# Up products of the feed-forward block: chosen steps in place of an even spread

## The edit

The even spread put a piece into steps 1, 2, 4, 5, 7, 8, 10, 11, 13, 14, 15, 17, 18, 20, 21, 23, 24, 26, 27, 29, 30 and 31. The changed kernel takes a list instead. The steps that have half an output are 7, 9, 11, ... 31. The value transposes of head 4 move from step 17 to step 16 (the others stay at 1, 8 and 24). All engines place their part of a piece by the same function, so all move together; the work is the same.

```diff
-        U_PIECES = 2 * HC
+        UP_STEPS = (1, 2, 3, 4, 5, 6, 8, 10, 12, 13, 14, 16, 18, 20, 21, 22, 24, 26, 27, 28, 29, 30)
+        assert len(UP_STEPS) == 2 * HC
...
         def values_step(h):
-            return 4 * h + (h % 4 == 0)
+            return 4 * h + (h == 0)
...
         def pieces(n):
-            if n < 0 or n >= S_TILES:
-                return range(0)
-            return range(U_PIECES * n // S_TILES, U_PIECES * (n + 1) // S_TILES)
+            return range(UP_STEPS.index(n), UP_STEPS.index(n) + 1) if n in UP_STEPS else range(0)
```

## The computation

```
# x, ctx: (4, 512, 512) float32; hidden size of the feed-forward block: 1365
x = x + attention(layernorm(x), Wq, bq, Wk, bk, Wv, bv, Wo, bo)      # 16 heads
x = x + gamma * cross(layernorm(x), ctx, ctx)                        # 8 heads of 64 rows
x = x + ffn(layernorm(x), w1, w3, w2)

def cross(q, k, v):      # per row b and head: q, k, v are 64 x 512
    sm = softmax(einsum("dq,dl->ql", q, k) / 8)                      # 512 x 512
    return einsum("ql,dl->dq", sm, v)

def ffn(x, w1, w3, w2):  # w1, w3, w2 rounded to three values times a mean
    h1, h3 = x @ w1q.T, x @ w3q.T                                    # 512 x 1365 each
    return (silu(h1) * h3) @ w2q.T
```

## Baseline

| | |
|---|---|
| time, median of 3 runs | 1157.07 us |
| profiled execution: its time | 1157.29 us |
| profiled execution: its span | 1155.5 us |
| granted TensorE clock, mean | 1.00 |
| busy, share of the span: PE / DVE / ACT / POOL | 97% / 65% / 47% / 41% |
| chain that ended last: PE / DVE / ACT / issue | 84% / 8% / 4% / 3% |
| L749 maximum of a score tile, DVE, mean | 685 ns |
| L669 exponential, ACT, mean | 687 ns |

### One profiled run, no edit

One profiled execution on the slowest core, in us unless ns is written; L12 is line 12 of the kernel. 1 busy time (PEld: TensorE's weight loads), 2 busy tenths in 40 slices (PEclk: granted clock), 3 DMA queues, 4 the chain that ended last, 5 costly groups with the idle time before them and its releaser, 6 DMA issues.

```text
span 1155.5 us, 15845 instructions
## 1 busy us (share of the span) xinstructions
PE 1116.3 (97%) x5816; PEld 938.2 (81%) x5816; DVE 749.4 (65%) x1376; ACT 543.0 (47%) x1129; POOL 468.6 (41%) x412
## 2 busy tenths in 40 slices
PE   4999999999999999999999999999999999999998
PEld 4888888878888878888888878778787878787886
DVE  6555547787757678765425344689867876887532
ACT  2455673324142366577415223177627762775130
POOL 1222326441332275664344030066517751775131
PEclk9999999999999999999999999999999999999999
DMA  7456544534334633312631022361024111410000
GB/s 237 134 183 182 172 167 150 170 122 168 124 123 129 192 91 127 93 37 90 236 109 40 34 98 52 140 189 47 2 81 129 47 47 46 120 46 1 38 1 36
DMA packets 54375, 122.19 MB, mean 106 GB/s; under 512 B 10025, under 2 KB 10025, under 8 KB 52250
## 3 DMA queue, kind: packets, MB, share of 16 engines
q1 hardware_dynamic: 54298, 121.18, 32.2%
HBM read 103.32 MB, written 17.84 MB: 105 GB/s over the span
## 4 chain that ended last, share of the span: by engine, by line
PE 84%; DVE 8%; ACT 4%; issue 3%; POOL 1%; DMA 0%; POOLq 0%; DVEq 0%; SPq 0%
PE bank L158 18%; PE bank L159 18%; PE bank L160 18%; PE bank L565 6%; PE bank L566 6%; PE bank L525 4%; PE bank L580 4%; PE bank L581 4%; PE bank L547 2%; PE bank L548 2%; PE bank L535 2%; PE bank L536 2%; POOL wal L1979 1%; DVE x1d L733 1%; DVE xmx L749 1%
## 5 line engine op out<-in xcount | busy, mean ns | idle before, releaser
L565 PE MATMUL bank<-x3h,w 128*128 128x512 f32 (+2 forms) x364 | 142.8, 395 | 1.5 <-DVE x3l L836 1.3
L566 PE MATMUL bank<-x3l,w 128*128 128x512 f32 (+2 forms) x364 | 139.8, 386 | 0.0
L1407 ACT ACTIVATE yh<-bank 128x512 fp32r<-128x512 f32 x64 | 38.1, 599 | 211.7 <-PE bank L160 211.7
L1979 POOL TENSOR_TENSOR wal<-raw_a,wah 128x512 fp32r<-128x512 f32 x44 | 60.6, 1405 | 116.8 <-ACT wah L1429 116.7
L158 PE MATMUL bank<-wah,gh 128*128 128x512 f32 x256 | 104.0, 406 | 2.8 <-POOL wal L1979 1.3
L917 POOL TENSOR_SCALAR pe_x<-pe_x,xri,gam 128x512 f32<-128x512 f32 x96 | 75.0, 782 | 72.2 <-DVE xri L753 69.4
L1984 POOL TENSOR_TENSOR wbl<-raw_b,wbh 128x512 fp32r<-128x512 f32 x64 | 88.1, 1401 | 36.0 <-ACT wbh L1449 35.7
L158 PE MATMUL bank<-yh,rh 128*128 128x512 f32 x256 | 100.2, 392 | 2.5 <-DVE xacc L1839 2.5
L1675 DVE TENSOR_TENSOR yl<-bank,yh 128x512 fp32r<-128x512 f32 x64 | 44.0, 691 | 88.1 <-ACT yh L1407 88.1
L158 PE MATMUL bank<-wah,ph 128*128 128x512 f32 x256 | 100.4, 392 | 0.3 <-POOL wal L1979 0.3
L159 PE MATMUL bank<-wal,gh 128*128 128x512 f32 x256 | 100.2, 391 | 0.0
(11 more groups left out here) (172 smaller groups left out, 3023.2 us busy)
## 6 DMA issues: line engine op xcount, KB each, us to landing
raw_a<-in_wk SPq DMA_DIRECT2D x8, 1024.0 KB, 5.5
raw_b<-in_wq SPq DMA_DIRECT2D x8, 1024.0 KB, 5.2
raw_a<-in_wo SPq DMA_DIRECT2D x8, 1024.0 KB, 5.1
raw_b<-in_wvt SPq DMA_DIRECT2D x8, 1024.0 KB, 4.9
ternary_scratch<-wraw SPq DMA_DIRECT2D x24, 341.2 KB, 3.0
x1d<-x_scratch SPq DMA_DIRECT2D x48, 128.0 KB, 3.0
kd<-in_ctx SPq DMA_DIRECT2D x48, 128.0 KB, 3.0
w<-ternary_scratch SPq DMA_DIRECT2D x2, 2730.0 KB, 10.8
```

The costliest lines, as they stand in the source:

```text
L565: pe.matmul(u_bank[w][0:m, cols], lhs, x3h[:, c, cols], start=c == 0, stop=False)
L566: mm = pe.matmul(u_bank[w][0:m, cols], lhs, x3l[:, c, cols], start=False, stop=c == CK - 1)
L1979: pool.tensor_tensor(wal[:, c, :], raw_a[:, c, :], wah[:, c, :].bitcast(F32), ALU.subtract).then_inc(s["wal_pool"], 1)
```

## On the chip

New time over old: 1.0056, so slower.

The changed kernel takes 1163.59 us (4 runs, 1162.6 to 1164.26) beside 1157.13 us for the kernel before (4 runs): 1.0056 times as long, 95% interval 1.0039 to 1.0073, so 6.5 us slower. The prediction was 1152.0 us.

What follows compares the result with a forecast made beforehand. The prediction took TensorE to bound turns 1 to 3, with VectorE close behind, and summed 1157.1 - 3.6 - 1.6 = 1151.9 us; it predicted 1152.0 us, range 1147.5 to 1156.5 us.

Steps and rivals of the forecast that it cites:

- TensorE bounds the turns, with VectorE close behind: Turns 1 to 3: in 30 us TensorE is busy 28.4 to 29.2 us, VectorE 25.3 to 27.9 us.
- The wait of the score matmul of step 4 goes: Start of each turn: step 3's new 1.9 us piece exceeds the longest wait, 1.4 us; 1.2 us a turn, 3.6 us won.
- A quarter of the other waits comes back: Turns 1 to 3: of the other 7 us of TensorE waits, 1.6 us won by filling steps such as 12, 16, 22.
- The longest waits stand at the start of a turn: Turn starts: maximum (0.69 us), exponential (0.79 us), then step 4's score matmul; longest wait 1.4 us.
- The move to step 16 makes a second place like step 8: Step 16: head 4's value tile and a query head fall together on VectorE, as in step 8; no size given.
- The strongest way to a slower time: Light steps around step 16: two 1.5 us waits a turn, 9 us against 5.2 us won, 1161 us; slower: 0.11.

## Review

### Why the prediction was wrong

The main cause of the slower time is the move of head 4's value transposes to step 16, in the company of the new list of steps for the up products: with that move alone undone the kernel took 1159.06 us in place of 1163.59 us, 1.0007 times the kernel before. In step 16 VectorE also normalises a query head (line 733). The value tile in front of it made VectorE wait 1.5 us for ScalarE and then set line 733 beside GpSimd's 1.29 us operation on the key, where it took 1.53 us in place of 0.53 us. Every maximum behind it was late, and with it the exponential that frees a score bank, so TensorE waited in steps 18 to 20. Steps 16 to 19 lost 5.2 us over the three turns, and 1.1 us with the move undone. With line 733 put ahead of the value tile, and everything else as changed, the kernel took 1159.47 us; with only the overlap with GpSimd taken away, 1160.98 us. The list of steps matters to it as the cover: with the even spread, the same move cost 1.3 us.

Here and below a loss or a win of some steps is the difference in the starts of their score matmuls between the two kernels, with 1.87 us taken off for each up product and 0.42 us for each value tile that only one of them has made by then. For the whole change it is, over the three turns, 0.85 us won in steps 0 to 4, 3.4 us lost in steps 10 and 11, 5.2 us lost in steps 16 to 19, 1.9 us won in steps 24 to 30, 0.9 us won in the others, and 1.5 us lost in the turn ends.

Point by point:

- *TensorE bounds the turns, with VectorE close behind.* Right, and the second half of the sentence was the one that counted. VectorE was busy 749.4 us before and 754.4 us after for the same instructions; 4.8 us of the difference is line 733, whose 24 instances took 19.9 us before and 24.7 us after. Those of step 16 grew by 2.9 us, those of step 12 by 2.2 us, and those of step 4 shrank by 0.3 us.
- *The wait of the score matmul of step 4 goes, because step 3 gets an up product: 1.2 us a turn, 3.6 us.* This step failed. The wait did go (0.8, 1.4 and 1.4 us in the three turns before, none after), but the up product put in front of it waited in its place, up to 1.1 us, 2.6 us in three turns, for the bank that VectorE frees when it works the up product before last (line 779). 0.2 us a turn was won at step 4, 0.65 us in all. The mistake was to take a wait on one product of VectorE's queue as an open slot for work that needs another product of the same queue, which was late for the same reason.
- *A quarter of the other waits comes back, 1.6 us, as empty steps are filled.* This step failed as well: score matmuls and half outputs waited 10.7 us before and 11.0 us after, although the start of the turn no longer counts among them. Filling empty steps was worth something: with head 4's values left in step 17, the list from step 16 on won 1.8 us by step 31. But its first half lost 2.4 us by step 16, 3.4 us in steps 10 and 11 less 1.0 us won elsewhere: steps 7, 11 and 15 had given their up products to steps 3, 6 and 12, and step 11 stands close behind the stall of step 8. With line 733 ahead of the value tile in steps 8, 16 and 24 that loss was gone (0.4 us won in steps 10 and 11), and the kernel took 1150.47 us. So what was lost there was the stall of step 8, which step 11's up product had covered.
- *The longest waits stand at the start of a turn.* Half right: score matmuls waited 3.5 us there before, and 3.4 us more behind step 24 (up to 1.15 us a turn, ahead of step 27's score matmul), the second place where value tile and query head fall together. The prediction counted only step 8.
- *The move to step 16 makes a second place like step 8.* Named, but put at nothing in the sum, and this is the step that cost most. The trace of before had the price in two durations of the same instruction: 1.53 us for line 733 in steps 8 and 24, 0.53 us in step 16 of turns 2 and 3. At 1 us of stretch and 0.7 us of value tile in each of three turns, it is a term of up to 5.1 us (an estimate), as large as the whole hoped-for gain; 5.2 us were lost in steps 16 to 19, of which 4.1 us came back with the move undone.
- *The strongest way to a slower time: light steps around step 16, 9 us of new waits at two places a turn against 5.2 us won, 1161 us.* This is near what happened, with a slower time given a chance of 0.11. The two places were steps 10 and 11 (3.4 us) and steps 16 to 19 (5.2 us), 8.6 us; the wins were 3.7 us in all and not 5.2 us, and the turn ends, 1.5 us, were not in it, which makes up the 2.6 us that were missing. Its reason was only in part the right one: of steps 15 to 19, called light, 16 and 18 do have up products, and what was late there was VectorE, behind the value tile.
- The turn ends, of which the prediction said nothing, lost 0.5 us each: step 31 gave up its up product (30.24 us from step 31 of turn 2 to the next turn before, 28.86 us after, 1.38 us less for 1.87 us less work). In turn 2 the half output behind it starts 0.81 us after the transposes ahead of it in place of 0.36 us, which is nearly all of it; the profile has it waiting there for the low half of the probabilities, 0.7 us in 3. No run undid it alone.

Line 733 is held by GpSimd's operation until that one ends: in step 16 of turn 2 it ended 0.28 us after it (912.94 and 912.67 us, each rounded). The Trainium skill, page "SBUF — State Buffer", section "Who interferes with whom", says that a tensor_scalar of VectorE in a two-port mode and a GpSimd instruction can't have the shared port pair together, and that the one that comes second is blocked for the whole of the other. The trace agrees in that the end of line 733 goes with the end of the other; that it ran in such a mode no row of the profile says, and 0.28 us is less than the 0.53 us it takes alone, so some of its time had passed before.

### What to carry to other kernels

When work is moved to fill a wait, ask which engine's queue ends that wait, and whether the moved work needs something later from the same queue; if it does, the wait moves with it. Where an instruction of VectorE has two durations in one trace (here 0.53 and 1.53 us), look on GpSimd for what runs beside the long ones, and before putting anything in front of that instruction, work out into which duration it falls. Within a step, put an operation that depends on nothing recent ahead of one that waits for another engine: that reordering alone, in three steps of a turn, took the changed kernel from 1.0056 to 0.9939 times the kernel before. How much of that the even spread would give with the same order was not run.

### What the runs showed of the hardware

Line 733, 128 x 512 float32 from and to SBUF with two scalars, took 0.53 us alone and 1.53 us beside a GpSimd tensor_tensor of 1.29 us that had begun at the same time. GpSimd's operation took 1.29 us with and without it, so there the whole loss was VectorE's. VectorE's maximum of a score tile, which reads PSUM, took 0.68 us, its usual time, while the same GpSimd operation ran (with the query head put first in step 16 alone: 909.85 us, GpSimd from 909.81 us).

Line 733 from 745 us on sorts without exception, in the traces of before and after: the 24 long instances (10 before, 14 after, 0.63 to 1.54 us) each ended 0.28 to 0.32 us after a GpSimd operation that had begun earlier or within 0.1 us of it, and beside none of the 22 short ones (0.53 to 0.54 us) had such an operation begun. The other way round it costs GpSimd time: its 128 x 512 operation of line 917 takes 0.76 to 0.79 us, and 0.87 to 1.00 us where it began inside a line 733. Groups of line 733 in the turns, kernel before and kernel after (busy us, mean ns):

```profile
L733 DVE TENSOR_SCALAR x1d<-x1d,stx 128x512 f32<-128x512 f32 x24 | 19.9, 828 | 0.0
```

```profile
L733 DVE TENSOR_SCALAR x1d<-x1d,stx 128x512 f32<-128x512 f32 x24 | 24.7, 1030 | 0.0
```

The recorded starts don't tell which of two such operations came first: with only the transposes moved, line 733 is recorded at 907.61 us, ahead of GpSimd's 907.69 us, and was held all the same (1.64 us), but VectorE's operation in front of it ended only at 907.69 us.
